# Attention kernel: turned scores from three products per head instead of four

**Profiler page.** How to read it: one execution, slowest core, us unless ns; L and a number is a source line. 1 busy time by engine, 2 the same in 40 slices (tenths; PEclk the granted TensorE clock), 3 DMA queues, 4 the chain that set the end, 5 groups by cost and what they waited for, 6 DMA issues and landing times.

```text
span 2447.7 us, 90636 instructions
## 1 busy us (share of the span) xinstructions
PE 2259.4 (92%) x35896; PEld 1464.0 (60%) x35896; DVE 1702.0 (70%) x2860; ACT 1728.4 (71%) x2604; POOL 1592.2 (65%) x1056
## 2 busy tenths in 40 slices
PE   8999958999999999999999999999999999999984
PEld 6777735655566665666556555666566655555642
DVE  5543425777777777777777777777777777777763
ACT  4332327778878777787787787877877787787861
POOL 4121135777777777777777776777777777777762
PEclk9999969999999999999999999999999999999996
DMA  9968622444444444444344444444444444444421
GB/s 275 281 209 235 194 89 70 117 115 117 118 114 114 118 115 116 118 115 117 111 118 119 115 114 114 113 118 115 115 118 118 114 113 115 114 119 116 119 80 56
DMA packets 338318, 310.92 MB, mean 127 GB/s; under 512 B 180224, under 2 KB 281856, under 8 KB 337920
## 3 DMA queue, kind: packets, MB, share of 16 engines
q1 hardware_dynamic: 337920, 305.36, 44.7%
HBM read 164.66 MB, written 105.98 MB: 111 GB/s over the span
## 4 chain that ended last, share of the span: by engine, by line
PE 46%; DVE 23%; ACT 7%; issue 5%; DMA 3%; SPq 2%; DVEq 0%; POOL 0%; ACTq 0%; POOLq 0%
PE psum L1065 12%; PE psum L966 10%; PE psum L1049 8%; PE psum L1028 7%; DVE q_low L1220 4%; ACT q_high L1136 4%; DVE mneg L1213 3%; PE psum L969 3%; ACT ef L1154 3%; DVE e L1235 3%; DVE sq L1254 2%; DVE outt L1313 2%; PE psum L1032 2%; PE psum L991 2%; DVE x1b L1313 1%
## 5 line engine op out<-in xcount | busy, mean ns | idle before, releaser
L1381 POOL TENSOR_TENSOR e<-ef,eh 73x1024 f32<-73x1024 f32 x320 | 681.1, 2129 | 300.4 <-ACT eh L1169 257.0
L1154 ACT ACTIVATE ef<-psum 73x1024 f32<-73x1024 f32 (+1 forms) x640 | 628.0, 1011 | 90.9 <-PE psum L1032 87.4
L1235 DVE TENSOR_TENSOR e<-psum,e 73x1024 f32<-73x1024 f32 x320 | 386.7, 1209 | 135.6 <-PE psum L1065 135.3
L1213 DVE TENSOR_REDUCE mneg<-psum 128x8 f16<-128x616 f32 (+3 forms) x512 | 446.9, 923 | 34.9 <-PE psum L991 34.1
L1065 PE MATMUL psum<-eh,gram 128*73 128x512 f16 x1280 | 340.9, 390 | 45.2 <-ACT ef L1154 16.0
L1049 PE MATMUL psum<-ef,values 128*32 128x256 f32 x5120 | 351.4, 389 | 7.7 <-DVE pip L1295 5.9
L1028 PE MATMUL psum<-q_high,keys 32*73 32x256 f16 (+2 forms) x6144 | 324.7, 258 | 34.0 <-DVE mneg L1213 21.6
L1169 ACT ACTIVATE eh<-ef 73x1024 f16<-73x1024 f32 x320 | 337.0, 1053 | 16.2 <-ACT ef L1154 0.4
L1220 DVE SCALAR_TENSOR_TENSOR q_low<-psum,q_high 128x640 f16<-128x640 f32 x128 | 105.5, 824 | 262.3 <-ACT q_high L1136 262.3
L1028 PEld LDWEIGHTS psum<-q_high,keys 32*73 32x73 f16 (+1 forms) x6144 | 186.9, 110 | 144.5 <-issue 68.7
L1162 ACT ACTIVATE ust<-psum 128x512 f32<-128x512 f32 x384 | 223.4, 594 | 67.1 <-PE psum L1049 60.5
(11 more groups left out here) (180 smaller groups left out, 4530.3 us busy)
## 6 DMA issues: line engine op xcount, KB each, us to landing
rb<-r_dram SPq DMA_DIRECT2D x128, 384.0 KB, 4.1
keys<-k_dram SPq DMA_DIRECT2D x128, 231.0 KB, 3.6
values<-v_dram SPq DMA_DIRECT2D x128, 192.5 KB
ust<-ust SPq DMA_DIRECT2D x512, 48.0 KB, 2.5
v_dram<-vst SPq DMA_DIRECT2D x64, 320.0 KB
out<-outt SPq DMA_DIRECT2D x64, 320.0 KB, 2.2
k_dram<-kst SPq DMA_DIRECT2D x32, 616.0 KB, 4.8
x<-in_x SPq DMA_DIRECT2D x32, 384.0 KB, 3.7
```

What stands on the lines that cost most here:

```text
L1154: act.activation(ef[l][0:m, unit_heads(n), :].rearrange("t h s -> t (h s)"), src, ACT.Exp, scale=SM).then_inc(s_exp[l], 1)
L1213: dve.tensor_reduce(dst, o, AX_X, ALU.max, negate=True).then_inc(s_max[l], 1)
L1235: dve.tensor_tensor(rest, banks(l, f"u{k}", 2)[0:m, :, :], rest, ALU.mult).then_inc(s_wr, 1)
L1381: pool.tensor_tensor(e2[0:m, k, :, :], ef[1][0:m, unit_heads(k), :], eh[0:m, unit_heads(k), :], ALU.subtract).then_inc(s_e2, 1)
```

**Starting point.**

- Time, median of 3 runs: 2455.07 us (2453.14 to 2455.76)
- Span of the profiled execution: 2447.7 us
- Mean granted TensorE clock: 0.981
- TensorE matmul busy: 2259.4 us (92%)
- VectorE busy: 1702.0 us (70%)
- ScalarE busy: 1728.4 us (71%)
- GpSimd busy: 1592.2 us (65%)
- Chain that ended last: PE 46%, DVE 23%, ACT 7%, issue 5%

**Computes.**

```python
# each layer, in float32
q = heads(x @ Wq); k = heads(text @ Wk); v = heads(text @ Wv)
p = softmax(einsum('bhsd,bhtd->bhst', q, k) / sqrt(16))
out = einsum('bhst,bhtd->bhsd', p, v)
# layer 1 also, with 4 image tokens (k_ip, v_ip)
qsem = l2norm(einsum('bhst,bte->bhse', p, text))
sem = einsum('bhse,bne->bhsn', qsem, l2norm(ip))
p_ip = softmax(q @ k_ip / sqrt(16) + 0.5 * sem) * mask
out = out + p_ip @ v_ip
x = out @ Wo + b + x
```

**Modification.** In the first stage, VectorE shuffles the low parts of the keys into the rows of the other head of the slot (in place) once the two units of a store have been taken, and adds the high parts to them. What was the block of low keys then holds, for head e, the high part in its own rows and the low part in the other head's rows. In the attention stage VectorE makes two twins of the high part of the queries, in which the rows of head e stand in both halves of the slot. The two products high x high and low x high become one, of the joined keys with the twin. The coarse scores are as before. The buffers are laid out flat and the semaphores follow.

```diff
+TWIN = [[e * D + i % D for i in range(SLOT)] for e in (0, 1)]
+OTHER = [(i + D) % SLOT for i in range(SLOT)]
...
     "dve": """
         1y10/4 1y11/4 0o/2 1y12/4 1y13/4 1y14/4 1w2/3 1y15/4 1y16/4 1y17/4 1y18/4 1y19/4 1ql/2 1s0/2 1s1/2
-        1s2/2 1s3/2 1w3/3 0d/1 1w4/3 0ql/0 1p/4 0s0/0 0s1/0 0s2/0 1d/3 0s3/0 1w0/2 1w1/2 1y0/3 1y1/3 1y2/3
+        1s2/2 1s3/2 1tw0/2 1tw1/2 1w3/3 0d/1 1w4/3 0ql/0 1p/4 0s0/0 0s1/0 0s2/0 1d/3 0s3/0 0tw0/0 0tw1/0 1w0/2 1w1/2 1y0/3 1y1/3 1y2/3
...
                 def results_of(kind, l, half):
 
+                    if kind in ("k", "kt"):
+                        b.reached(sp, s_kboth, 2 * 6, slot * 6 + half * 3 + (l if kind == "k" else 2) + 1)
+                        return
...
+            def move_lows(u):
+                kind, l, _, half = KV_USES[u]
+                lows = keys_part(kind, l, half, 1).bitcast(I32)
+                dve.stream_shuffle(lows, lows, OTHER).then_inc(s_klow, 1)
+
+            def join_parts(b, slot, u):
+                kind, l, _, half = KV_USES[u]
+                b.reached(dve, s_klow, 2 * 6, slot * 6 + half * 3 + (l if kind == "k" else 2) + 1)
+                highs, lows = (keys_part(kind, l, half, low) for low in (0, 1))
+                dve.tensor_tensor(lows, lows, highs, ALU.add).then_inc(s_kboth, 1)
...
+                    before = u - 1 if u and KV_USES[u - 1][0:3:2] in (("k", 1), ("kt", 0)) else None
+                    if before is not None:
+                        wait_taken(dve, b, slot, before)
                     if kind in ("k", "kt"):
                         for e in (0, 1):
...
+                            if e == 0 and before is not None:
+                                move_lows(before)
...
                     ins.then_inc(s_taken[False], 1)
+                    if before is not None:
+                        join_parts(b, slot, before)
...
+        twin = [sb(f"twins{l}", [P, 2, PW // 2], I32) for l in both]
...
                 if c == 0:
                     b.reached(pe, s_ql[l], 1, 1)
+                    b.reached(pe, s_tw[l], 2, 2)
                     b.reached(pe, s_mt[l], 1, 1)
...
-                    for low, q in ((0, qh[l]), (0, ql[l]), (1, qh[l])):
+                    for both_parts, q in ((0, ql[l]), (1, twin[l][:, e, :].bitcast(F16))):
                         for rows, o in tiles:
-                            pe.matmul(o, keys(l, low, c)[rows, e, 0:n], q[rows, cols], start=(low == 0 and q is qh[l]),
+                            pe.matmul(o, keys(l, both_parts, c)[rows, e, 0:n], q[rows, cols], start=(both_parts == 0),
                                       stop=False)
...
+            def twins(l, b, e):
+                b.reached(dve, f_t[l], CW, 0)
+                b.reached(dve, s_qh[l], 1, 1)
+                dve.stream_shuffle(twin[l][:, e, :], qh[l][:].bitcast(I32), TWIN[e]).then_inc(s_tw[l], 1)
```

More of the change, by code:

```diff
@@ L264, in keys_and_values @@
         cl = sb("cl", [P, 2, EC, CT], F16)
-        kst = [sb(f"kst{l}", [P, 2, HB, 2, 2, 2, T], F16) for l in both]
-        ktail = sb("ktail", [P, 2, HB, 2, 2, T], F16)
+        kst = [sb(f"kst{l}", [P, 2, HB, 2, 4 * T], F16) for l in both]
+        ktail = sb("ktail", [P, 2, HB, 2, 2 * T], F16)
         kist = sb("kist", [P, 2, CW, CB * IP], F16)
@@ L284, in keys_and_values @@
         s_khigh = sem("key_highs")
+        s_klow, s_kboth = sem("key_lows_moved"), sem("keys_with_both_parts")
         s_taken = {True: sem("kv_taken_by_act"), False: sem("kv_taken_by_dve")}
@@ L355, in store @@
                         results_of("k", l, half)
-                        keys = kst[l][:, half, :, :, :, :, :].rearrange("p b h c e t -> p b (h c e t)")
+                        keys = kst[l][:, half, :, :, :].rearrange("p b h n -> p b (h n)")
                         sp.dma_start(dst[l][:, :, 0:8 * T], keys).then_inc(s_kstored[half], 16)
@@ L360, in store @@
                         for copy in (0, 1):
-                            tail = ktail[l * HALF:(l + 1) * HALF, half, :, :, :, :].rearrange("p b h e t -> p b (h e t)")
+                            tail = ktail[l * HALF:(l + 1) * HALF, half, :, :, :].rearrange("p b h n -> p b (h n)")
                             sp.dma_start(dst[l][copy * HALF:(copy + 1) * HALF, :, 8 * T:], tail)\
@@ L507, in by_head, with keys_part @@
             return ap.rearrange("p (h d) -> p h d", d=D)
+        def keys_part(kind, l, half, low):
+            if kind == "k":
+                return kst[l][:, half, :, low, :]
+            return ktail[:, half, :, low, :]
         def half_keys(kind, l, c, half, low, e):
             if kind == "k":
-                return kst[l][:, half, :, low, c, e, :]
-            return ktail[:, half, :, low, e, :]
+                return kst[l][:, half, :, low, (2 * c + e) * T:(2 * c + e + 1) * T]
+            return ktail[:, half, :, low, e * T:(e + 1) * T]
         def wait_stored(eng, b, slot, kind, half, l):
@@ L772, in attention @@
         s_xh, s_xl, s_rs = [early.s_xh, sem("x_high1")], [early.s_xl, sem("x_low1")], pair("residual")
-        s_qh, s_ql = pair("q_high"), pair("q_low")
+        s_qh, s_ql, s_tw = pair("q_high"), pair("q_low"), pair("twins")
         s_max, s_mt, s_exp = pair("maxima"), pair("maxima_turned"), pair("exponentials")
@@ L792, in wait_free, with keys @@
             turn_banks.wait(eng, freed, b, l, *uses)
-        def keys(l, low, c):
-            lead = low * 4 * T + c * 2 * T if c < 2 else 8 * T + low * 2 * T
+        def keys(l, both_parts, c):
+            lead = both_parts * 4 * T + c * 2 * T if c < 2 else 8 * T + both_parts * 2 * T
             return ke[l][:, lead:lead + 2 * T].rearrange("p (e t) -> p e t", e=2)
@@ L1314, in output @@
                                          ALU.add).then_inc(s_xo[l], 1)
-            program("dve", {"s": maxima, "ql": query_rests, "d": inverses, "w": weighted, "y": ip_softmax,
+            program("dve", {"s": maxima, "ql": query_rests, "tw": twins, "d": inverses, "w": weighted, "y": ip_softmax,
                             "p": attended_ip, "o": output})
```

**Effect.** Change in run time: -0.49%.

The changed kernel takes 2441.28 us (median of 4 runs, 2435.41 to 2444.39), beside 2454.11 us for the kernel before. The ratio is 0.9951, with a 95% interval of 0.9934 to 0.9969: about 13 us are won, where 51 were forecast. The time lies outside the range that was given, 2380 to 2438 us.

What follows compares the result with a forecast made beforehand. It took TensorE, busy 476 us of 500, as the attention stage's fullest engine, though not quite alone on the path. About three quarters of 70 us, less 2 us, gave 2455 - 51 = 2404 us; predicted 2403, range 2380 to 2438.

Steps and rivals of the forecast that it cites:

- TensorE saves 70 us: Attention stage, turned scores: dropping one of four matmul rounds removes 0.55 us per batch and layer, 70 us over 128.
- Three quarters of it come through: Attention stage: about three quarters of the 70 us shorten the kernel, since the other engines' chains stay as long.
- The twins take 0.42 us each and are mostly hidden: VectorE, attention stage: 1.7 us per batch, 107 us in all, mostly hidden in idle times of 1.12 and 2.62 us.
- The join of the keys takes 2.1 us and disappears behind TensorE in the first stage: VectorE, first stage: shuffle and addition, about 10 us per chunk of eight batches, absorbed by eight banks; costs 0 to 5 us.
- The strongest way to the other side, a slow shuffle, 2475 us: Attention stage: shuffle at twice the estimate outlasts VectorE's idle time by 0.7 us per layer, takes back 90 us; slower 0.10.
- 77% busy means that VectorE has room: Attention stage: with the twins added, VectorE goes from 77% to about 82% of the stage.

**Why the prediction was wrong: four of the six shortened steps lie beside the chain that closes the period.**

**The main cause.** The attention stage repeats with a period that a chain of waits through four engines closes. A batch has six steps of turned scores that the change shortens, first, middle and last of each layer, and four of the six lie beside that chain. With the product left out of just those four steps, which hold 42 of TensorE's 70 us, the kernel's ratio to the kernel before was 1.0006 (0.9994 to 1.0019). With it left out of the other two it was 0.9954, about as much as the whole change brings, 0.9951.

The chain can be followed in the timeline of the changed kernel. Bracketed are idle times before an instruction and what ended them:

```profile
1208.70 0.70 ACT L1168 ACTIVATE q_high<-psum 128x640 f16<-128x640 f32 x1 [0.36 <-PE psum L1000]
...
1209.30 1.01 ACT L1186 ACTIVATE ef<-psum 73x1024 f32<-73x1024 f32 x1
...
1210.42 1.06 ACT L1201 ACTIVATE eh<-ef 73x1024 f16<-73x1024 f32 x1
...
1211.62 2.13 POOL L1418 TENSOR_TENSOR e<-ef,eh 73x1024 f32<-73x1024 f32 x1 [0.24 <-ACT eh L1201]
...
1213.71 1.65 POOL L1385 TENSOR_TENSOR al<-ust,ah 128x768 f16<-128x768 f32 x1
...
1215.31 1.82 POOL L1380 TENSOR_TENSOR ust<-ust,rb 128x768 f32<-128x768 f32 x1
...
1217.25 0.84 ACT L1224 ACTIVATE ah<-ust 128x768 f16<-128x768 f32 x1 [1.00 <-POOL ust L1380]
...
1218.23 1.64 POOL L1385 TENSOR_TENSOR al<-ust,ah 128x768 f16<-128x768 f32 x1 [1.10 <-ACT ah L1224]
...
1218.68 1.25 DVE L1291 TENSOR_SCALAR sq<-n 96x64 f32<-96x64 f32 x1
```

The query of layer 0 ends on TensorE; ScalarE copies it and makes exponentials and their halves. GpSimd then works without a gap from 1211.62 to 1217.13 us, waits 1.10 us for ScalarE's copy `ah`, and works for 1.64 us more. The first step of the image tokens' softmax on VectorE ends at 1219.93 us, 0.06 us after GpSimd at 1219.87, having stood 1.25 us in the timeline for 0.2 us of work. Behind it VectorE makes layer 0's output, GpSimd splits it, and TensorE's next query, the maxima and the first turned scores of layer 1 lead back to the query of layer 0.

The middle step of layer 0 runs on TensorE right ahead of the query of layer 1, and the first step of layer 1 right ahead of the query of layer 0. These two are on the way around. Of the other four, the middle and last of layer 1 run while GpSimd's part of the chain goes on, the first of layer 0 while VectorE works through the softmax, and the last of layer 0 while ScalarE and VectorE take up the query of layer 1. Shortened there, TensorE only arrives earlier where the chain isn't ready: the step on VectorE grew from a median of 0.91 us to 1.19 us, though it does the same and GpSimd sets its end as before.

Even the two steps on the chain gave only half of the 0.43 us by which they got shorter. The median period, between ends of the softmax step, fell by 0.22 us, and followed link by link it fell in two places. From the end of the softmax step to the next query of layer 1 it was 7.40 us and is 7.25, where the middle step of layer 0 got 0.21 us shorter: GpSimd's low part of the input (`xl`) ended 0.30 us ahead of that query in the kernel before and ends 0.15 us ahead of it now, so it comes last. From the end of ScalarE's copy of the maxima (`mt`) to the query of layer 0 it was 1.33 us and is 1.26, where the first step of layer 1 got 0.21 us shorter: in 62 of 64 batches of the changed kernel VectorE's weighted exponentials (`e`) came last there.

```profile
1206.07 0.35 PEld L997 LDWEIGHTS psum<-xh,wq 128*128 128x128 f16 x4 [0.32 <-DVE e L1272]
```

With the product left out of these two steps alone, and no twins, the same two links measured 7.25 and 1.27 us. All other links of the chain are the same to 0.02 us in the kernel before, the changed one and this one.

Cause and effect were tried. With the first step of the softmax made a reduction over one element, which doesn't wait for GpSimd, the kernel before took 2436.67 us and the changed one 2414.26 us, beside 2453.27 us: ratios 0.9943 and 0.9853. The gain of the change rose from 13 to 22 us. Of the 0.30 us between the periods of these two kernels 0.15 and 0.06 us lie in the same two links as before. What holds back the remaining 48 of TensorE's 70 us then was not isolated.

Point by point:

- *TensorE saves 70 us.* Right as work: rounds start 0.11 us apart in both traces, and a quarter of the rounds is gone. TensorE's busy time on the page, where the durations of successive rounds overlap, fell by 52 us, from 2259.4 to 2207.6; what makes the difference was not looked into.
- *Three quarters of it come through.* This is the step that failed. Its reason, that the other engines' chains stay as long, pointed the right way, but no chain was followed and the share was not worked out; behind it stood TensorE's busy share, 476 us of 500, which told nothing of which steps lie on the chain. With the product left out of all six steps and nothing added, 16 of the 70 us came through (ratio 0.9934, 0.9910 to 0.9957). In its place: four of the six steps gave nothing, and the two on the chain gave about half of what they got shorter.
- *The twins take 0.42 us each and are mostly hidden.* Right: they start 0.42 us apart, and the kernel before with the twins made, waited for and not read had the ratio 1.0000 (0.9983 to 1.0016). The 4 us between leaving the product out (0.9934) and the change itself (0.9951) lie within the intervals.
- *The join of the keys takes 2.1 us and disappears behind TensorE in the first stage.* Right in the outcome: 0.85 and 1.09 us were measured, and the last copy of values started at 317.8 us with it and between 315.8 and 317.8 us in seven kernels without it. The 2.1 us do not follow from 535 ns for 308 elements, which give 1.07 us for the 616 words and 2.14 us for the 1,232 elements; they need the addition to take half the time per element, for which no row was given and which the trace of the changed kernel then showed.
- *The strongest way to the other side, a slow shuffle, 2475 us.* It did not come. Nor do its 0.7 us per layer follow from its rows: at twice the estimate a pair takes 1.68 us, which outlasts 1.12 us of idle time by 0.56 us and 2.62 us not at all. The other end that should have been named is that TensorE's saving stays unused.
- *77% busy means that VectorE has room.* True, but part of VectorE's busy time was waiting: a median of 0.7 us per batch in the first step of the softmax alone, which the profile counts as busy.

My first explanation after the result fell too: that the chain runs through the norms' transfer to DRAM and back. With the norms taken from the batch before, the period of the kernel before stayed at 31.63 us (31.62 without).

**What to carry to other kernels.**

In a software-pipelined kernel, don't multiply a saving by an engine's share of busy time: find the chain that closes the period, step by step around one period, and count only the part of the saving that lies on it. Leaving the work out of single steps, even with wrong values, tells in one run which of them are on it. And compare an instruction's duration with that of its equals: a step of VectorE from SBUF to SBUF that lasts four times as long as the next one and ends with GpSimd's is a wait, and the same work in another form, here a reduction over one element, can take it out.

**What the runs showed of the hardware.**

- A scaling of 96x64 float32 from SBUF to SBUF took 0.18 to 0.19 us on VectorE when it did not wait for GpSimd. In 60 of 64 batches of the kernel before it ended some 0.05 us after a GpSimd instruction with operands in SBUF, and so it took a median of 0.91 us there, 1.19 us in the changed kernel and up to 1.9 us. The profile counts the wait as busy time. A reduction over one element with the same input and output took 0.20 to 0.22 us in all 64 batches, beside GpSimd too.
- Two shuffles of 320 words on 128 partitions start 0.42 us apart; in place, 616 words take 0.85 us and 308 take 0.51 us.
- A time that hardly varies (7.25 us from the norms' copy to the end of the softmax step, within 0.01 us in about three quarters of the batches) need not be the duration of the transfer in between: it stayed at 7.23 us when the transfer was no longer waited for.
